# What the result sends of a mixture-of-experts loop wait for

### What is the reference?

```python
cw = (one_hot(topk_idx, E) * topk_w[..., None]).sum(1)   # weights of the 4 chosen experts
hg = jnp.einsum('nh,eih->nei', xf, Wg)
hu = jnp.einsum('nh,eih->nei', xf, Wu)
act = jax.nn.silu(hg) * hu
y = jnp.einsum('nei,ne,ehi->nh', act, cw, Wd)            # H = 256, I = 128, E = 16
...
return (x + y + shared)                                  # then the second layer norm
```

### Which lines change?

The four result sends of a quad stand in two pairs, each behind one wait for the same number of later quads. The first pair waited for the count of products `e_mul` and now waits for the count of gate/up products `gu_mm`; the second pair waited for the count of low parts `a_l` and now waits for the count of turned activations `at_mm`.

```diff
                 for i in range(tiles_of(q)):
                     if i % 2 == 0:
-                        at_least_alone(pool, "a_l" if i else "e_mul", quads_begun(q))
+                        at_least_alone(pool, "at_mm" if i else "gu_mm", quads_begun(q))
                     nc.gpsimd.indirect_dma_start(
                         out=y_buf, out_offset=bass.IndirectOffsetOnAxis(ap=y_ids[:, q % IDS, i:i + 1], axis=0),
                         in_=y_sent[:, i, :], in_offset=None, bounds_check=TOP * N - 1, oob_is_err=False) \
```

### Where does the old version spend its time?

How to read it: one execution, slowest core, us unless ns; L and a number is a source line. 1 busy time by engine, 2 the same in 40 slices (tenths; PEclk the granted TensorE clock), 3 DMA queues, 4 the chain that set the end, 5 groups by cost and what they waited for, 6 DMA issues and landing times.

```text
span 660.4 us, 11746 instructions
## 1 busy us (share of the span) xinstructions
PE 544.3 (82%) x3143; PEld 459.7 (70%) x3143; DVE 416.6 (63%) x1123; ACT 376.1 (57%) x969; POOL 322.4 (49%) x361
## 2 busy tenths in 40 slices
PE   6897999999999999866686788788877778786884
PEld 5584767777676867555586687677877677776773
DVE  5795889888897988674442533333333365665686
ACT  4767677686858582813433544555554455556653
POOL 3502122675757576754654355554445555444510
PEclk9999999999999999997797788888898898899888
DMA  7973021323333223288354476444445676866578
GB/s 197 285 253 137 33 98 64 132 98 129 102 125 106 107 93 106 88 290 294 130 189 145 131 232 197 142 145 144 142 138 158 195 249 205 278 202 219 174 287 281
DMA packets 69094, 110.92 MB, mean 168 GB/s; under 512 B 11204, under 2 KB 52421, under 8 KB 68520
## 3 DMA queue, kind: packets, MB, share of 16 engines
q1 hardware_dynamic: 55800, 74.23, 36.2%
q0 software_dynamic: 12672, 35.67, 14.6%
q10 hardware_dynamic: 560, 0.27, 0.1%
HBM read 61.50 MB, written 49.69 MB: 168 GB/s over the span
## 4 chain that ended last, share of the span: by engine, by line
PE 32%; another core or an unknown queue 22%; ACT 19%; DVE 12%; issue 10%; DMA 2%; ACTq 2%; SPq 0%; POOL 0%; POOLq 0%; DVEq 0%
PE psum L824 4%; PE psum L758 4%; PE psum L760 4%; PE psum L759 4%; PE psum L902 3%; ACT y_out L1362 3%; DVE xc L1512 3%; ACT row L1362 2%; PE psum L1042 1%; ACT y_w L1373 1%; ACT y_pair L1362 1%; ACT y_ids L1371 1%; PE psum L793 1%; PE psum L1016 1%
## 5 line engine op out<-in xcount | busy, mean ns | idle before, releaser
L669 POOL DMA_INDIRECT x_buf<-row,row_id x128 | 127.6, 997 | 71.6 <-issue 45.9
L2122 DVE TENSOR_TENSOR e_act<-g_act,psum 128x512 f32<-128x512 f32 x36 | 24.6, 684 | 122.7 <-ACT g_act L1347 97.5
L1032 PE MATMUL psum<-ew_gu_hi,t_hi 128*128 x286 | 90.8, 318 | 1.8 <-issue 1.8
L661 POOL TENSOR_TENSOR m<-xc,zs 128x512 f32<-128x512 f32 x32 | 41.4, 1315 | 100.5 <-DVE shift L1590 57.4
L1034 PE MATMUL psum<-ew_gu_hi,t_lo 128*128 x286 | 87.3, 305 | 1.6 <-issue 1.6
L1033 PE MATMUL psum<-ew_gu_lo,t_hi 128*128 x286 | 87.3, 305 | 1.2 <-issue 1.2
L1347 ACT ACTIVATE g_act<-psum 128x512 f32<-128x512 f32 x36 | 21.6, 601 | 109.2 <-remote 100.1
L747 POOL DMA_INDIRECT y_buf<-y_out,y_ids x56 | 55.2, 985 | 58.1 <-ACT y_w L1373 22.1
L1512 DVE SCALAR_TENSOR_TENSOR xc<-psum,cw_taps,xc 128x511 f32<-128x511 f32 (+2 forms) x96 | 70.8, 739 | 5.3 <-ACT halo_x L1168 3.9
L1042 PE MATMUL psum<-ident,e_act 128*128 128x128 f32 x143 | 26.3, 312 | 53.0 <-DVE e_act L2122 44.3
L1032 PEld LDWEIGHTS psum<-ew_gu_hi,t_hi 128*128 128x128 f32 x286 | 61.8, 216 | 2.6 <-issue 2.6
(11 more groups left out here) (263 smaller groups left out, 1442.7 us busy)
## 6 DMA issues: line engine op xcount, KB each, us to landing
tiles_in<-x_buf SPq DMA_DIRECT2D x143, 144.0 KB
y_pair<-y_buf SPq DMA_DIRECT2D x20, 512.0 KB
y_in<-y_buf SPq DMA_DIRECT2D x12, 512.0 KB, 7.0
xT<-in_x_T SPq DMA_DIRECT2D x8, 512.0 KB
xtok<-in_x_tok SPq DMA_DIRECT2D x8, 512.0 KB
gu_hi_buf<-w_hi_now SPq DMA_DIRECT2D x8, 512.0 KB, 2.6
x_buf<-pad_row SPq DMA_DIRECT2D x17, 144.0 KB
raw_gu<-in_wg_T SPq DMA_DIRECT2D x16, 128.0 KB, 3.3
```

What stands on the lines that cost most here:

```text
L669: nc.gpsimd.indirect_dma_start(out=x_buf, out_offset=bass.IndirectOffsetOnAxis(ap=row_id[t % ROWS][:, b, k:k + 1], axis=0), in_=row[t % RO ...
L1032: pe.matmul(o, t_hi[par][:, k, r], w_hi, start=k == 0, stop=False)
```

### How fast was the old version?

| what | value |
|---|---|
| profiled execution, time | 662.12 us |
| its span in the trace | 660.4 us |
| TensorE busy | 544.3 us (82%) |
| VectorE busy | 416.6 us (63%) |
| ScalarE busy | 376.1 us (57%) |
| GpSimd busy | 322.4 us (49%) |
| chain that ended last: TensorE, unknown queue, ScalarE, VectorE | 32%, 22%, 19%, 12% |
| ScalarE idle ahead of `g_act`, put down to "remote", 350 to 600 us | 88.3 us, 21 times |
| GpSimd, one result send (L747) | 0.98 us, 136 of them from 374.9 to 632.1 us |

### Faster or slower?

Change in run time: -4.8%.

The kernel with the change takes 627.24 us (median of 4 runs, 621.9 to 630.21), beside 658.8 us for the kernel before in 4 runs. The ratio is 0.9518, with a 95% interval of 0.9436 to 0.9600. The forecast was 650 us with a range of 640 to 664 us: the direction was right, and the gain is 31.6 us where some 9 were expected.

A forecast was written before the change was run, and what follows sets the result against it. The prediction took ScalarE, mostly stalled in a loop through the result sends, to set the quad's period. Some 19 quads saving 0.55 us each gave about 10 us, hence 650 us, with a range of 640 to 664 us.

The forecast's parts named there:

- the loop through the sends: Expert loop, steady quad: sends, 0.98 us, activation and product make 8.0 us; the change leaves about 6.7 us.
- the two runs of eight sends stay: Expert loop: the two places where eight sends run in a row stay as they are.
- the floor of 7.2 to 7.5 us: Steady quads: TensorE, its clock and ScalarE work behind a stall keep quads at 7.2 to 7.5 us, not 6.7.
- 19 times 0.55: Expert loop's gain: some 19 of 36 quads have the 8 us period and save 0.55 us each, about 10 us.
- ScalarE's supply held: Before the gate activation: something feeding ScalarE, perhaps its instructions, is held while sends run; 3.76 us idle, source unknown.
- The feared side: Earlier sends hold ScalarE mid-sequence, costing 0.4 us in each of 19 quads: 667 us; chance of slower by over 0.5% 0.20.

### Why the forecast had the direction right and the gain too small

**The main cause.** Before the change a steady quad (four tiles of 128 tokens, one turn of the expert loop) took 8.0 us, because the loop went round through the four result sends: sends 4.85 us; 0.95 us more until the count of the finished gate/up product shows, though the product had ended 1.6 to 3.1 us before that; activation 0.64; product 0.69; 0.85 to the next send. Activation and product stood between the held count and the next send. With the changed waits a send follows on TensorE's count directly: sends 4.85 us, 0.91 until the count of the turned activations shows, 0.77 to the next send, together 6.53 us, the period in the trace. The 17 quads of 7.9 to 8.1 us in the trace before, against 21 of 6.4 to 6.8 us after, are the bulk of it: 17 x 1.45 is 25 us of the 35 us that the loop has lost. The rest lies in the other quads: before the change seven activations stand over 9 us behind the one ahead, after it two. That the sends hold the count is shown by leaving out the second pair of every quad, with the first pair behind its old wait: the two sends are over 1.1 us before the gate/up product ends, its count shows 0.01 us after it, a steady quad takes 5.62 us, and the time is 582.49 us. With the first pair's changed wait on top it is 585.68 us, so that wait is worth something only where the sends hold the gate/up count. Leaving sends out also takes away what they move; which part of a send does the holding is not shown.

**Which place the sends take, not how soon they leave.** With the changed waits but a whole quad later, the kernel took 629.7 us; with the old waits but a quad sooner in the first half, 655.58 us beside 656.41 us for the kernel before. So the gain is not from results that leave sooner, or from buffers that come free sooner.

**Right: the loop through the sends, though after the change it runs another way.** The forecast put the 8.0 us together out of sends, 0.98 us after them, activation and product, and said that the change takes activation and product (about 1.4 us) out of it, which leaves 6.7 us. Measured are 6.53. But it took the four sends of a quad to stay back to back, with the turned activations there before the third is due, and the next run to start behind the gate/up product. In the kernel after the change the gate/up count shows at once (0.01 us), the turned activations' count is held for 2 us, and the wait for it parts the two pairs of a quad: GpSimd passes it at 451.50 us and sends at 452.24. That the length agrees to 0.2 us is in part luck: whichever of TensorE's counts is held, four sends and a held count stand in the loop. The path of the forecast is seen with the changed waits one quad later, where the gate/up count is the held one and the period is 6.71 us.

**Right: the two runs of eight sends stay.** At two places, where the number of quads by which the sends are put off changes, eight of them follow each other. The forecast left these as they were. Before the change they stand with distances between activations of 10.8 and 10.1 us; after it, with 12.2 us each, 3.5 us more in all, for which the forecast had nothing.

**Wrong: the floor of 7.2 to 7.5 us, which is the step that failed.** The forecast said that TensorE, its clock and the ScalarE work behind a stall would not allow a quad as short as the sends' loop, and took 7.16 us from a quad near 422 us in which the sends happened to start with the activation. That quad stood in the disorder behind a run of eight sends and was no floor: a count was held in it too. The turned activations ended at 425.02 us, their count showed at 427.64, and ScalarE's high part, its results and the next activation had to wait for it:

```profile
427.66 0.60 ACT L1354 ACTIVATE a_hi<-psum 128x512 fp32r<-128x512 f32 x1 [2.92 <-remote]
```

TensorE's own work needs no more than 5.62 us a quad, as the kernel with half the sends showed. So a steady quad gained 1.45 us and not the 0.55 us of the forecast: 17 of them make the 25 us above, where the forecast had 19 times 0.55, which is 10. The clock did not hold the quads up either. Before the change it stood in spells at 1.2 GHz, and the quads with and without such a spell took the same 8.0 us; over eight steady quads after the change it was 1.00 of 2.4 GHz. Of the four pauses of about 2.16 us that TensorE made in eight steady quads before the change, three were followed by such a spell, and after the change there were neither such pauses nor spells in these quads. The Trainium skill, page "TensorE: Matmul & The Clock Gate", section "HAM oscillation — how this bites in real kernels", describes a loop in which the engine's waits bring its slow state back each time, and advises to order the work so that it stays warm. The two traces agree with it, with one of the four pauses (485.86 to 488.04 us) not followed by a spell.

**Wrong in name: what was held.** The forecast had ScalarE's supply held, perhaps its instructions. The trace excludes that: between 430 and 500 us the instruction queues moved eight packets in all, for every engine, at times that follow no period, while a stall stands in each quad. What comes late is the raising of TensorE's semaphores, and everyone who waits for one is late with it: in the kernel after the change, ScalarE (`a_hi` at 451.50 us) and GpSimd itself (next send at 452.24) were both released by the count of the turned activations, seen at 451.47 us and ended at 449.41. The name did not change the sum. It would have shown that the second pair's new wait can be late as well: `at_mm` is a count of TensorE too, and after the change it is the one that the loop goes through. The Trainium skill, page "Perfetto Trace Analysis", section "Summary: the profiler window per engine type", says that the profile shows an estimated end for TensorE and hides the spreading of its semaphore; with no sends under way the two are mostly 0.01 us apart here, and under a run of four sends up to 3.1.

**Neither half carries it alone.** With the first pair's wait alone changed the kernel took 644.3 us beside 656.4, with steady quads of 6.3 to 7.1 us but stretches of 14.6 and 14.5 us where the sends' distance changes; with the second pair's alone, 659.3 us. My own theory, made before that run, had put the first of these at 650 to 662 us, with quads of 8.0: it took a held count to show 0.95 us after the last send has ended. In that kernel the turned activations' count showed at 471.01 us, 0.58 us before the last send ended, and the same loop took 6.39 us.

**The feared side did not come.** The forecast's way to a slower kernel was that sooner sends would hold ScalarE in the middle of its sequence. They do: `a_hi` waits 2.3 us in every steady quad. But the results behind it (1.56 us) and the down product still fit into 6.53 us.

### What carries over to other kernels?

Where a loop has a constant period that no engine's work explains, add up the pieces between one event and its next occurrence, across engines that are not busy. Then find the release that comes late, and let the next long piece wait for that release itself, not for the work of a third engine behind it. Take a floor for the new period from the busy time per turn of the engine that is left (here 5.6 us), not from one quad that looks similar. When a wait is put down to an unknown source, compare the end of the instruction that raises its semaphore with the time the semaphore changes.

### What did the runs show of the hardware?

- A count raised by TensorE shows 0.01 us after the recorded end of its instruction, but under a run of indirect sends of GpSimd (0.98 us each, 1.29 us from start to start) it may come up to 3.1 us late. In the steady quads of the kernels before and after, of the one with the waits a quad later and of the one with only the second pair changed, the late gate/up or turned activations' count shows 0.8 to 1.0 us after the last send of the run has ended. With only the first pair changed it shows while the last send still runs. Under runs of eight sends, delays of 4.35 and 5.18 us are recorded.
- Counts of VectorE and ScalarE were not seen to be late, under sends either: in the kernel before, `a_hi` ends at 473.42 us, while the send of 472.81 us runs, and its count shows at 473.43; `a_lo` ends at 474.15, while the next send runs, and its count shows at 474.16.
- It does not hit every count under sends. In the kernel after the change the gate/up count shows at once, at 445.74 us, 0.03 us after the run's first send began. With runs of two sends behind the old wait the turned activations end 0.5 us after the first send began (444.17 beside 443.63 us) and their count shows at once; behind the new wait they end within the second send (447.20 us) and their count is 0.94 us late.
- The tile loads of the hardware queue are not what holds the counts: in the kernel after the change their packets run from 444 to 447.6 us, when the gate/up count shows at once, and they are absent from 441 to 444 us, the greater part of the time in which the turned activations' count is being held (442.85 to 444.95 us).
- What it is in a send that holds the counts, the making of its descriptors, its data or its completion, was not tried and stays open, as does what decides when within a run a held count shows. The last send's own completion counts come a little after the held count (478.94 to 479.11 us beside 478.62 in the kernel before), so in that kernel the held count does not wait for these.
